# Cross-attention and mixture-of-experts kernel: another order of the attention units on all engines

**Trace summary.** The page is one execution under the profiler, slowest core; times in us unless marked ns, Lnnn a source line. Parts: engine busy times, 40 slices in busy tenths (PEclk is TensorE's granted clock), DMA queues, the critical chain, the costliest instruction groups (busy, mean ns, idle before and its releaser), DMA issues.

```text
span 2321.1 us, 48231 instructions
## 1 busy us (share of the span) xinstructions
PE 2227.9 (96%) x16404; PEld 1891.1 (81%) x16404; DVE 1348.3 (58%) x2889; ACT 1128.2 (49%) x2683; POOL 732.6 (32%) x836
## 2 busy tenths in 40 slices
PE   6999999999999999999968999999997999999999
PEld 4788888888888888888756799999996888888887
DVE  4466666666666656666646477677666543434434
ACT  2667667667666666676653255555553110110100
POOL 1133443443444444444404133222224311211110
PEclk9999999999999999999978999999998999999999
DMA  5111121121121121111223577677677432223121
GB/s 131 35 56 60 43 65 50 49 66 50 49 66 47 53 62 45 58 58 45 73 68 120 170 242 247 224 239 249 230 233 260 139 93 73 84 72 99 54 73 37
DMA packets 167913, 241.86 MB, mean 104 GB/s; under 512 B 53456, under 2 KB 96464, under 8 KB 167856
## 3 DMA queue, kind: packets, MB, share of 16 engines
q1 hardware_dynamic: 149680, 194.89, 26.6%
q0 software_dynamic: 18176, 46.21, 6.8%
HBM read 193.64 MB, written 47.41 MB: 104 GB/s over the span
## 4 chain that ended last, share of the span: by engine, by line
PE 91%; DMA 3%; DVE 2%; ACT 1%; issue 1%; POOL 1%; SPq 0%; ACTq 0%; DVEq 0%; POOLq 0%
PE prep_ps L55 36%; PE s_ps L55 21%; PE pt_ps L55 8%; PE pt_ps L1038 8%; PE tail_ps L1049 4%; PE s_ps L1029 4%; PE tail_ps L55 2%; PE prep_ps L988 2%; PE prep_ps L1013 1%; PE tail_ps L1076 1%; PE tail_ps L1066 1%; DMA ctx_in<-in_ctx_dram 1%; PE tail_ps L1055 1%; PE prep_ps L1018 1%; DMA qd_in<-in_L_ffn_sw_down_dram 1%
## 5 line engine op out<-in xcount | busy, mean ns | idle before, releaser
L55 PE MATMUL prep_ps<-wkvT,ctxT 128*125 128x512 f32 x1152 | 295.6, 406 | 5.2 <-DVE ctxT L648 3.8
L55 PE MATMUL prep_ps<-ctxT,wkvT 128*128 128x376 f32 x1536 | 294.5, 341 | 0.0
L693 DVE TENSOR_REDUCE neg_max<-s_ps 112x2 f32<-112x750 f32 x256 | 237.9, 931 | 95.2 <-PE s_ps L1029 95.2
L916 ACT ACTIVATE probs<-s_ps,neg_max 112x375 f32<-112x375 f32 x512 | 289.3, 583 | 2.9 <-DVE neg_max L693 2.9
L923 ACT ACTIVATE pT<-pt_ps 125x448 f32<-125x448 f32 x384 | 210.4, 548 | 161.7 <-PE pt_ps L1038 138.9
L55 PEld LDWEIGHTS prep_ps<-ctxT,wkvT 128*128 128x128 f32 x1536 | 258.8, 188 | 0.2
L1038 PEld LDWEIGHTS pt_ps<-ident,probs 112*125 112x125 f32 x1536 | 215.3, 190 | 52.0 <-issue 23.1
L55 PEld LDWEIGHTS prep_ps<-wkvT,ctxT 128*125 128x125 f32 x1152 | 209.3, 188 | 56.0 <-DVE ctxT L648 3.1
L1038 PE MATMUL pt_ps<-ident,probs 112*125 112x112 f32 x1536 | 239.3, 279 | 14.4 <-ACT pT L923 14.2
L1516 POOL DMA_INDIRECT picked<-expert_rows,rows x112 | 113.5, 1013 | 440.1 <-DVE total L1626 368.4
L1264 POOL DMA_INDIRECT xg<-xn_rows,slots x64 | 117.3, 1833 | 310.2 <-DMA slots<-slot_tokens 300.1
(11 more groups left out here) (234 smaller groups left out, 4557.9 us busy)
## 6 DMA issues: line engine op xcount, KB each, us to landing
ctx_in<-in_ctx_dram SPq DMA_DIRECT2D x32, 750.0 KB
gate_in<-in_L_ffn_w_gate_dram SPq DMA_DIRECT2D x32, 704.0 KB, 4.6
up_in<-in_L_ffn_w_up_dram SPq DMA_DIRECT2D x32, 704.0 KB, 6.1
down_in<-in_L_ffn_w_down_dram SPq DMA_DIRECT2D x32, 512.0 KB, 7.1
expert_rows<-y SPq DMA_DIRECT2D x32, 512.0 KB, 2.8
x_in<-in_x_dram SPq DMA_DIRECT2D x32, 224.0 KB, 2.7
x_res<-in_x_dram SPq DMA_DIRECT2D x32, 224.0 KB, 2.7
base_rows<-base SPq DMA_DIRECT2D x32, 224.0 KB
```

Source lines behind the costliest of these rows:

```text
L55: done = nc.tensor.matmul(out, left[i], right[j], start=first and n == 0, stop=last and n == 2)
L693: dve.tensor_reduce(neg_max[:, 2 * p:2 * p + 2], s_ps[0:N, two, 0:M], axis=AX.X, op=ALU.max, negate=True).then_inc(max_ready, 1)
L916: act.activation(probs[:, c % 2, head % HG, 0:M], s_ps[0:N, head % HG, 0:M], ACT.Exp, bias=neg_max[:, head:head + 1], accum_out=sums[k][:, ...
```

**Old kernel.**

| | before |
|---|---|
| median of 3 runs | 2314.02 us (2311.81 to 2314.97) |
| profiled execution: time, span | 2322.88 us, 2321.1 us |
| busy in the span: PE, PE weight load, DVE, ACT, POOL | 2227.9 (96%), 1891.1 (81%), 1348.3 (58%), 1128.2 (49%), 732.6 (32%) us |
| busy from 60 to 1150 us (1090 us): PE, DVE, ACT, POOL | 1071.4, 694.8, 748.4, 456.3 us |
| granted clock from 60 to 1150 us | 1.00 |
| PE's waits from 100 to 1150 us | for ACT xnT 14.0 us (29 times), for DVE ctxT 1.3 us (once) |

**Task.**

```python
# B, N, D = 32, 112, 512; M = 375 context rows; 16 heads of 32
def xattn(x, cond):                      # x is layer-normed
    q = qdq(x) @ qdq(wq).T + bq
    k, v = split(cond @ wkv.T + bkv)
    attn = softmax(einsum('bnhd,bmhd->bhnm', q, k) / sqrt(32))
    o = einsum('bhnm,bmhd->bnhd', attn, v)
    return qdq(o) @ qdq(wp).T + bp
x = x + xattn(layernorm(x), ctx)
x = x + ffn(layernorm(x))                # rms norm, top 4 of 32 experts, capacity 256, shared expert
```

**Patch.** The lists of the four engines in ORDER get another sequence. On TensorE, S1 moves from behind T0 to behind v1, S2 from behind T3 to behind pos, S3 from behind oqT to behind PV0; k3 and k0 come ahead of v0, and k2, k1 and v2 stand later, v2 behind qT. VectorE, ScalarE and GpSimd follow. Since the order of the projections sets their PSUM banks, batch 0's projections are put in the same order, and on VectorE the steps that quantise wp are spread otherwise between them. No operation is added, removed or resized; FINAL is as before.

```diff
--- before.py
+++ after.py
@@ -254,14 +254,14 @@
 
 class Attention:
     ORDER = {
-        "tensor": ("ctx0 o ctx1 S0 ctx2 xnT ctx3 logits v1 T0 S1 pos T1 v0 T2 k3 T3 S2 PV0 T4 k2 T5 k0 T6 oqT S3 T7 "
-                   "xqT wp T8 v2 T9 PV1 q T10 k1 T11 PV2 qT PV3").split(),
-        "vector": ("o_sums ctx0 o ctx1 M0 ctx2 ctx3 M1 logits LN r_sum r_probs r_top r_id r_expert ln_mv r_chosen "
-                   "r_mask o_top p_pick o_scale M2 p_slot M3 o_inv k3 x_norm M4 x_top p_valid p_row x_scale p_drop1 "
-                   "x_inv p_drop2 M5 k2 M6 k0 M7 wp x1 p_drop3 x1_stats p_int x1_mv h q xn p_next k1 qT").split(),
-        "scalar": ("ctx0 ctx1 ctx2 xnT ctx3 E0 logits E1 T0 T1 v1 E2 E3 v0 T2 k3 T3 T4 E4 k2 T5 E5 PV0 T6 oqT k0 T7 "
-                   "xqT E6 T8 E7 v2 T9 PV1 rms T10 k1 T11 PV2 qT PV3").split(),
-        "gpsimd": ("o o_int x_res ln_mv x_int x1_mv base q rms scatter").split(),
+        "tensor": ("ctx0 ctx1 o S0 ctx2 xnT ctx3 logits v1 S1 T0 k3 T1 k0 T2 pos S2 oqT T3 v0 xqT T4 PV0 S3 T5 wp T6 q "
+                   "T7 k2 T8 PV1 T9 k1 T10 PV2 qT T11 v2 PV3").split(),
+        "vector": ("LN o_sums ctx0 ln_mv o ctx1 M0 ctx2 ctx3 M1 logits x_norm o_top x_top r_sum M2 r_probs r_top "
+                   "o_scale o_inv M3 r_id r_expert r_chosen r_mask x_scale p_pick x_inv k3 p_slot M4 M5 p_valid k0 "
+                   "p_row p_drop1 p_drop2 M6 wp p_drop3 p_int x1 M7 x1_stats x1_mv p_next q k2 k1 h qT xn").split(),
+        "scalar": ("ctx0 ctx1 ctx2 xnT ctx3 E0 logits E1 v1 T0 E2 k3 E3 T1 k0 T2 oqT E4 T3 E5 T4 v0 PV0 xqT T5 T6 E6 "
+                   "T7 E7 T8 PV1 T9 k2 k1 T10 qT rms PV2 T11 v2 PV3").split(),
+        "gpsimd": ("o ln_mv o_int x_res x_int x1_mv q rms base scatter").split(),
     }
     FINAL = {
         "sync": ("hgu0 hx hgu1 hd0 hd1 hgate xnT@29 hgu2 xres@31 hgu3 base@30 xn@30 w0 hd2 rt@29 xnT@30 hgu4 base@31 "
@@ -853,7 +853,7 @@
         for part in ("max", "scale", "mult", "add", "int"):
             quantise(0, part)
         dve.wait_ge(rows_loaded, 16 * 7)
-        for name, part in (("k3", "max"), ("k2", "scale"), ("k0", "mult")):
+        for name, part in (("k3", "max"), ("k0", "scale")):
             stage(name, 0, 0)
             quantise(1, part)
         dve.wait_ge(scales_loaded[0], 16)
@@ -861,6 +861,8 @@
         dve.tensor_scalar(bq_row[:, :], bq_row[:, :], DH ** -0.5, None, ALU.mult)
         dve.wait_ge(quant_step[0], 10)
         stage("q", 0, 0)
+        quantise(1, "mult")
+        stage("k2", 0, 0)
         quantise(1, "add")
         stage("k1", 0, 0)
         stage("qT", 0, 0)
@@ -950,15 +952,15 @@
         for u in range(2 * DC):
             act.wait_ge(wkv_full, u + 1)
             act.activation(wkvT[0][:, u % DC, u // DC * D:u // DC * D + D], s_ps[:, u % HG, :], ACT.Copy).then_inc(wkv_hi, 1)
-        for name in ("ctx0", "ctx1", "ctx2", "ctx3", "v1", "v0"):
+        for name in ("ctx0", "ctx1", "ctx2", "ctx3", "v1"):
             stage(name, 0, 0)
         act.wait_ge(rows_loaded, 16 * 7)
-        for name in ("k3", "k2", "k0", "xqT", "v2"):
+        for name in ("k3", "k0", "v0", "xqT"):
             stage(name, 0, 0)
         weights_turned(0, 0)
         weights_turned(0, 1)
-        stage("k1", 0, 0)
-        stage("qT", 0, 0)
+        for name in ("k2", "k1", "qT", "v2"):
+            stage(name, 0, 0)
 
         def output_weights_turned():
             weights_turned(1, 0)
@@ -1132,12 +1134,12 @@
         for name in ("ctx0", "ctx1", "ctx2", "ctx3"):
             stage(name, 0, 0)
         pe.wait_ge(wkv_lo, 2 * DC)
-        for name in ("v1", "v0", "k3", "k2", "k0", "xqT", "v2"):
+        for name in ("v1", "k3", "k0", "v0", "xqT"):
             stage(name, 0, 0)
         weights_turned(0, 0)
         weights_turned(0, 1)
         pe.wait_ge(wT_done, 2)
-        for name in ("q", "k1", "qT"):
+        for name in ("q", "k2", "k1", "qT", "v2"):
             stage(name, 0, 0)
         pe.wait_ge(zeros_made, 4)
         pe.wait_ge(consts_made, 8)
```

**After the run.** The edit hardly moved the run time (+0.41%).

The changed kernel took 2322.88 us, the median of 6 runs (2319.79 to 2327.54), against 2314.18 us for the kernel before: a ratio of 1.0041, 95% interval 1.0028 to 1.0054. A second set of runs gave 2324.44 against 2316.19 us, 1.0033 (1.0021 to 1.0045). So it is about 8 us slower.

A forecast was written before the change was run, and what follows sets the result against it. The prediction took TensorE to set the pace, at 35.30 us a pass. Its terms summed as 2314 - 6 (packing) + 12 (waits) - 2 (start) = 2318 us, range 2300 to 2336.

The forecast's parts named there:

- Closer packing on TensorE: In the loop, neighbouring units on TensorE follow each other more closely: estimated 0.2 us less a pass, about 6 us over 31 passes.
- New waits for ScalarE: In the loop, transposes of probabilities wait for ScalarE's copy from their one PSUM bank: most of 0.4 us a pass, 12 us.
- The wait that was feared ahead of v1: In the loop, context transpose ctx1's split follows a later o and may hold v1 back by 0.1 us.
- The start 2 us faster: Ahead of the loop, the start should win some 2 us, since v2 no longer stands ahead of q.
- The way to the other side: Copies and exponentials fit, new waits vanish, closer packing stays, wait ahead of logits partly closes: 2303 us; chance of faster 0.37.

**Why the time went up by 8 us, and why the forecast of it was right only in its sum.**

The forecast was 2318 us, slower by 4; 2322.88 was measured, slower by 8.7 us, inside the range of 2300 to 2336. The direction and the range held, the reasons did not: none of the three terms that made up the forecast came as it stood, and that their sum fell near the measured time is luck.

**The main cause is the stretch ahead of the loop and the first passes, not the steady pass.** A steady pass took 35.30 us before and 35.30 to 35.31 after. What grew is the way from VectorE's scaling of q of the first batch to the first o (the transpose unit of the tail), from 44.1 and 45.3 us in two traces of the kernel before to 47.2 and 49.3 us in two of the changed one, some 3.5 us on the mean, of which 0.3 is only one more context transpose that now stands ahead of o. The three passes behind it grew from 105.7 to 108.3 us, 2.6 us. Together that is some 6 of the 8 us. The rest is not located: in these traces the changed kernel scales q 1.2 us earlier on the mean and begins the shared expert 5.2 us later, and single executions of one kernel differ by as much.

**Why the start is slower.** The first batch's q is scaled by rows of wq_scale that make a round trip: the scales are stored by a 2 KB DMA at 28 to 30 us and loaded back by one that is issued at 42.3 to 45.3, so that VectorE has them at 46.6 to 49.6 us in all seven traces with this round trip, in whatever order TensorE works. In the kernel before, TensorE's matmul of q ended 1.6 and 0.1 us ahead of q's scaling: the projection v2 was done, and k1 ran meanwhile. The new order brings q to TensorE some 6 us earlier, and its matmul ended 4.8 and 6.2 us ahead of the scaling. TensorE then stood still for 2.67 and 4.96 us ahead of k1, for the PSUM bank that q occupies (before: 2.70 and 1.20 us ahead of qT, the transpose of q), and had k1, qT and v2 still to do. From q's scaling to the first scores it took 10.1 and 12.1 us instead of 5.8 and 5.5. Part of that comes back, as the loop's first v1 ran at the half clock in the kernel before (5.19 and 4.42 us) and at the full clock in the changed one (3.0 us).

With the rows loaded early, the changed kernel took 1.0005 of the time of the kernel before (0.9994 to 1.0016) instead of 1.0033, and the first o came 4 to 7 us earlier; that kernel leaves out the real scales and has the same work in the same sizes. The kernel before was not run with early rows; from the gaps of 1.6 and 0.1 us the estimate is that it would gain at most 2 us. That is the evidence that this wait is what the changed kernel pays most for. How the price is shared between the wait and the units behind it is open: with v2 alone moved back ahead of q the time was 1.0027 (1.0018 to 1.0036) against 1.0033 and 1.0041, and the intervals overlap. The Trainium skill ("DMA: Bandwidth & Descriptors", section "Rules for kernel authors") says to issue a DMA early, compute, and wait for its semaphore late; the trace agrees, as the order that had more projections done ahead of the wait had q's matmul done only 0.1 and 1.6 us too early, and the other 4.8 and 6.2.

**Step by step.**

- *Closer packing on TensorE, 0.2 us a pass, 6 us in all: wrong, nothing came.* The step took a projection ahead of scores to lose 0.08 us, which was about right (the projection v1 takes 2.96 us ahead of scores against 2.87 ahead of a transpose, and v2 3.00 against 2.90 ahead of the last products with v). It missed that the units that left one neighbour got another of equal cost: in one pass the transposes of the probabilities together went from 5.39 to 5.46 us, the projections from 17.21 to 17.41, and against that the context transposes, of which the first two now follow each other directly, fell from 2.30 to 2.08, and the tail and router units from 4.72 to 4.69. It sums to 0.
- *New waits for ScalarE, 0.4 us a pass, 12 us in all: wrong, none came.* From 100 to 1150 us TensorE waited 12.0 us, all of it ahead of the logits (14.0 before). The step took the closest spacing seen between two transposes of probabilities, 1.35 us, for the least possible one. In the changed kernel one starts 1.23 us after the other, and ScalarE's copy between them is done 0.07 us ahead of it. The wait that was feared ahead of v1, for the context split, did not come in the steady passes either.
- *The start 2 us faster: wrong in sign.* The order of the first batch alone, put into the kernel before, made it 2.5 us slower. q did come earlier on TensorE, by 5.5 to 7 us. The step looked at TensorE's queue and not at what VectorE waits for, though the wait of TensorE ahead of qT, 2.7 us in the first trace of the kernel before, pointed to q's scaling as the thing that ends last.
- *The way to the other side, 2303 us with all waits gone: its premise came true, its time did not.* The waits were absent, and the one ahead of the logits shrank from 14.0 to 12.0 us, but the gain from packing was absent too, and the start cost more.

So two wrong terms of +12 and -6 stood where the steady pass gave 0, and a wrong -2 where the start and the first passes gave about +6.

**The two halves.** With the first batch (batch 0) in its old order and the loop in the new one, the kernel took 1.0013 of the time of before (1.0004 to 1.0022, 3 us); with batch 0 in the new order and the old loop 1.0011 (1.0001 to 1.0020, 2.5 us). Both together are 1.0033 to 1.0041, and the intervals are too wide to say whether they do more together than one by one. The traces show one thing that was seen only with both: in all four traces with the new loop and batch 0's q ahead of k2 and k1 (two of the changed kernel, one with v2 moved back, one with early rows), the first three passes took 108.3 us; in the one trace with the new loop and batch 0 in its old order 106.8, in the three with the old loop 105.7. The 1.5 us between 106.8 and 108.3 are one v1 unit at the half clock. Here it is in the changed kernel (4.57 us) and in the kernel before (3.03), a timeline of PE of each:

```profile
98.47 4.57 PE L55 MATMUL prep_ps<-wkvT,ctxT 128*125 128x512 f32 x12 [1.30 <-DVE ctxT L648]
```

```profile
96.11 3.03 PE L55 MATMUL prep_ps<-wkvT,ctxT 128*125 128x512 f32 x12 [1.30 <-DVE ctxT L648]
```

TensorE has the same idle stretches ahead of it in both (1.62, about 0.3 and 1.30 us, between 89 and 99 us), and the granted clock falls to 0.50 between 100 and 102 us in the one and stays at 1.00 in the other. Why it falls only there stays open, and with one trace of each half it could be chance. The 1.1 us that the new loop adds to these passes by itself are delays of about 0.1 us at several units (the output projection 0.95 instead of 0.87 us) and of 0.24 us at a context transpose, that are gone in the steady passes; they were not traced further.

**What to carry to other kernels.**

Where two orders of the same units keep an engine busy without waits, compare the sum over the whole pass: a cheap neighbour gained in one place is lost in another, and here 35.30 us stayed 35.30. When the order of a loop forces the order of what stands ahead of it, look there for what comes from outside the engine, a DMA that makes a round trip above all, and keep enough independent work between its issue and its first use. And a spacing seen in a trace without a wait is an upper bound of what is needed, not the need itself.

**What the runs showed of the hardware.**

- A 2 KB store followed by a 256 KB load that depends on it took from 28.6 to about 47.7 us in the start of this kernel; the load by itself landed 4.3 us after its issue at 43.4, so nearly 15 us went by before it could be issued. Other loads were in flight, but they explain it only in part: the store writes 512 single words, and the second store of the same form (the scales of wp) held its load back for 8.3 us, from 42.33 to 50.66, in the run with early rows, where the DMA engines were busy for only 5% of that time. A run with the store in another form was not made. SP's issues of that second store and of its load:

```profile
42.33 0.44 SPq L502 DMA_DIRECT2D weight_scales<-w_s  x1
50.66 0.33 SPq L505 DMA_DIRECT2D wp_scale<-weight_scales  x1
```

- After TensorE had idled for 4.96 us ahead of k1, its granted clock was 0.50 (1.2 GHz) from 48 to 58 us, and k1 took 4.13 us, v2 4.68 where full clock gives about 2.3 and 3.0. The Trainium skill ("TensorE: Matmul & The Clock Gate", section "What's actually happening") says that "the default state is throttled, and activity releases the throttle"; the trace agrees, as the clock was back at 1.00 by 60 us with TensorE busy again. So that wait cost more than its own length. The kernel before had its own half-clock stretch a little later, from 53 to 60 us, with v1 at 4.42 us, so this is no cost of the changed order alone.
